# Attention scores from two float32r parts in 64-row strips instead of three bf16 parts in 128 rows, with operand stacks laid out through main memory

## What was changed

Queries and keys are split into two float32r parts. Their four products (32 rows) and two rows for the maximum fill a strip of 64 partitions, so that a pair of heads shares one stack, one head in each half; a score product reads the 64 rows of its head. The parts of a batch are written to a buffer in main memory, four times 256 KB for the queries and as much for the keys, and two transfers each on GpSimd's queue read them back into the strips. For the first batch SyncE's queue writes them, for the second GpSimd's. TensorE lays out the first three pairs. A unit of maxima is one query tile of both heads of a pair; the maxima run twelve units ahead of a step. Score tiles, transposed maxima and other small evacuations share a ring of three banks in one fixed order. Within a quarter of a step the order on TensorE is now tile, unit of maxima, two tiles, unit of maxima, tile, values. GpSimd runs its transfers, the splitting of the maxima and the staging of values in one order of its own. The products with the values stay float32.

```diff
...
-NSPLIT = 3
-
-PRODUCTS = sorted(((i, j) for i in range(NSPLIT) for j in range(NSPLIT)), key=sum)
-EARLY = sum(1 for i, j in PRODUCTS if i + j < NSPLIT)
-QK_ROWS = NSPLIT * NSPLIT * DH
-ROWS = QK_ROWS + NSPLIT
-FIRST = 3
-BLOCK = 32
-RING_FROM = 2
-LEAD = 7
-
-FIRST_ORDER = [(c, j) for js in ((0, 1), (2, 3)) for c in (0, 1) for j in js] + [(c, j) for c in (2, 3) for j in range(GH)]
-
-FIRST_OF_LAST = GH * (NT * (G - 2) + RING_FROM)
+PARTS = 2
+PAIRS = B * H // 2
+PB_PAIRS = H // 2
+SEP = 64
+BLOCK = 2 * PARTS * DH
+LAID = 3
+FILLED = PAIRS - 4
...
+
+def tiles_of(g):
+    return FIRST_ORDER if g == 0 else [(c, j) for c in range(NT) for j in range(GH)]
+
+
+TURNS = list(OPENING)
+for g in range(G):
+    for c, j in tiles_of(g):
+        TURNS += AHEAD_OF.get((g, c, j), []) + [("e", g, c, j)]
+TURN = {key: n for n, key in enumerate(TURNS)}
+RING = 3
 
...
         gate_hiddenT = sb("gate_hiddenT", [P, 2, FF])
         out_T = sb("out_T", [P, B, M, D])
...
-        pick_q = sb("pick_q", [P, BLOCK // DH, DH, GH], BF16)
-        pick_k = sb("pick_k", [P, NSPLIT, NSPLIT, BLOCK // DH, DH, GH], BF16)
-        Qst = sb("Qst", [P, B * H, L], BF16)
-        Kst = sb("Kst", [P, B * H, L], BF16)
-        Vaug = sb("Vaug", [P, G, NT, GH, DH + 1])
+        key_bias = sb("key_bias", [P, 1])
+        Qst = sb("Qst", [P, PAIRS, L], F32R)
+        Kst = sb("Kst", [P, PAIRS, L], F32R)
         Vst = sb("Vst", [P, NT, GH, VW])
         probs = sb("probs", [P, 2, GH, L])
-        maxes = sb("maxes", [P, 2, 2 * NT])
-        max_rest = sb("max_rest", [P, 2, 2 * NT])
-        max_split = sb("max_split", [P, 2, NSPLIT, 2 * NT], BF16)
-        max_rows = sb("max_rows", [NSPLIT * 2 * NT, 2, P], BF16)
+        maxes = sb("maxes", [P, 2, 2, NT])
...
-        def stack(queue, ready, b, o, n):
-            part = PRODUCTS[n][o]
-            queue.wait_ge(S[("qk_hi", "qk_mid", "qk_lo")[part]], 2 * b + o + 1)
-            queue.dma_start((Qst, Kst)[o][DH * n:DH * (n + 1), H * b:H * (b + 1), :], qk_split[:, o, b, part, :]
-                            ).then_inc(ready, 16)
-
-
-
+        def turn_over(engine, *key):
+            engine.wait_ge(S["ring_done"], TURN[key] + 1)
+
+        def source_of(b, o, part):
+            return parts[:, o, part, :].bitcast(F32) if b == 0 else parts_1[:, o, part, :]
+
+        def keep(queue, b, o, part):
+            queue.wait_ge(S[("qk_hi", "qk_lo")[part]], 2 * b + o + 1)
+            for term, of in enumerate(TERMS):
+                if of[o] == part:
+                    queue.dma_start(kept_rows[b, o, :, :, term].rearrange("i c a l -> (i c) a l"), source_of(b, o, part)
+                                    ).then_inc(kept[b][o], 16)
+
+        def stack_rows(queue, b, o):
+            first = LAID if b == 0 else 0
+            queue.wait_ge(kept[b][o], 16 * len(TERMS))
+            for i in range(2):
+                queue.dma_start((Qst, Kst)[o][SEP * i:SEP * i + BLOCK, PB_PAIRS * b + first:PB_PAIRS * (b + 1), :].bitcast(F32),
+                                kept_rows[b, o, i, :, :, first:].rearrange("c m a l -> (c m) a l")
+                                ).then_inc(stacked[b][o], 16)
...
+        def ring_bank(key):
+            return RING_BANK[TURN[key] % RING]
+
+        def ring_free(pe, key):
+            if TURN[key] >= RING:
+                pe.wait_ge(S["ring_done"], TURN[key] - RING + 1)
...
+            for part in range(PARTS):
                 for o in range(2):
-                    for n in (n for n in range(len(PRODUCTS)) if PRODUCTS[n][o] == part):
-                        stack(sp, S["stack_second"], 1, o, n)
-
-            def maxima_row(hq, u):
-                sp.wait_ge(S["m_evac"], hq + 1)
-                sp.dma_start(Qst[QK_ROWS:ROWS, bass.ds(2 * hq, 2), :], max_rows[:, u, :]).then_inc(m_row[u], 16)
-
-            for hq in range(4):
-                if hq == 2:
-                    second_stacks(0)
-                    second_stacks(1)
-                maxima_row(hq, hq % 2)
-            second_stacks(2)
-
-
-            with sp.Fori(2, B * H // 4) as i:
-                for u in range(2):
-                    maxima_row(2 * i + u, u)
...
+            def fill_stacks(first, end):
+                for to, value in ((Kst, -1.0), (Qst, 0.0)):
+                    pool.memset(to[:, first:end, :].rearrange("p a l -> p (a l)").bitcast(F32), value
+                                ).then_inc(S["stack_fill"], 1)
+
...
@@ -391,19 +390,15 @@
                     pool.tensor_tensor(shift[:, b, :], shift[:, b, :], lb, ALU.add).then_inc(S["shift_ready"], 1)
 
 
-            def split_max(hq, u, early=False):
-                mx, part, rest = maxes[:, u, :], max_split[:, u], max_rest[:, u, :]
-                pool.wait_ge(S["s_maxed"], 4 * hq + 4)
-                if not early:
-                    pool.wait_ge(S["m_tr"], hq - 1)
-                pool.tensor_tensor(part[:, 0, :], mx, zeros[:, :], ALU.add).then_inc(S["m_hi"], 1)
-                pool.wait_ge(S["m_hi"], hq + 1)
-                pool.tensor_tensor(rest, mx, part[:, 0, :], ALU.subtract).then_inc(S["m_rest"], 1)
-                pool.wait_ge(S["m_rest"], hq + 1)
-                pool.tensor_tensor(part[:, 1, :], rest, zeros[:, :], ALU.add).then_inc(S["m_mid"], 1)
-                pool.wait_ge(S["m_mid"], hq + 1)
-                pool.tensor_tensor(part[:, 2, :], rest, part[:, 1, :], ALU.subtract).then_inc(S["m_split"], 1)
-
+            def split_max(pair):
+                slot = pair % 2
+                mx, part = maxes[:, slot], max_split[:, slot]
+                pool.wait_ge(S["s_maxed"], 4 * pair + 4)
+                if pair >= 2:
+                    pool.wait_ge(S["ring_filled"], TURN["max", pair - 2] + 1)
+                pool.tensor_copy(part[:, :, 0, :].bitcast(F32R), mx).then_inc(S["m_hi"], 1)
+                pool.wait_ge(S["m_hi"], pair + 1)
+                pool.tensor_tensor(part[:, :, 1, :], mx, part[:, :, 0, :], ALU.subtract).then_inc(S["m_split"], 1)
 
             def stage_values(g, first=False):
                 for kc in range(NT):
...
+            def split_second():
+                for o in range(2):
+                    turn_over(pool, "qk", o)
+                    pool.tensor_copy(parts_1[:, o, 0, :].bitcast(F32R), qk_full[:, o, :]).then_inc(S["qk_hi"], 1)
+                    pool.wait_ge(S["qk_hi"], B + o + 1)
+                    pool.tensor_tensor(parts_1[:, o, 1, :], qk_full[:, o, :], parts_1[:, o, 0, :],
+                                       ALU.subtract).then_inc(S["qk_lo"], 1)
+                    keep(pool, 1, o, 0)
+                    keep(pool, 1, o, 1)
+
+            stack_rows(pool, 0, 0)
+            split_max(0)
+            stack_rows(pool, 0, 1)
+            pool.wait_ge(S["ring_filled"], TURN["x", LAID - 1, 1] + 1)
+            for o in range(2):
+                pool.wait_ge(kept[0][o], 16 * len(TERMS))
+            fill_stacks(FILLED, PAIRS)
+            split_max(1)
+            split_second()
+            pool.wait_ge(S["v_evac"], 1)
             stage_values(0, first=True)
-
-
-            def rest_of_second():
-                for o in range(2):
-                    pool.wait_ge(S["qk_full"], o + 1)
-                    pool.wait_ge(S["qk_hi"], B + o + 1)
-                    pool.wait_ge(S["qk_lo"], o + 1)
-                    pool.tensor_tensor(qk_rest[:, o, :], qk_full[:, o, :], qk_split[:, o, 1, 0, :], ALU.subtract
-                                       ).then_inc(S["qk_rest"], 1)
-
-            def last_of_second(o):
-                pool.wait_ge(S["qk_mid"], B + o + 1)
-                pool.tensor_tensor(qk_split[:, o, 1, 2, :], qk_rest[:, o, :], qk_split[:, o, 1, 1, :], ALU.subtract
-                                   ).then_inc(S["qk_lo"], 1)
-
-            split_max(0, 0, early=True)
-            rest_of_second()
-            split_max(1, 1, early=True)
-            last_of_second(0)
-            last_of_second(1)
             pool.wait_ge(S["ld_rows"], 16 * 4)
-            pool.wait_ge(S["rows_ready"], 2)
+            split_max(2)
+            stack_rows(pool, 1, 0)
+            stack_rows(pool, 1, 1)
+            turn_over(pool, "rows", 1)
             for b in range(B):
                 pool.tensor_tensor(shift[:, b, :], rows[:, b, 2, :], row_in[:, 4, :], ALU.add).then_inc(S["tanh_in"], 1)
-            pool.wait_ge(S["v_evac"], NT * B)
-            split_max(2, 0)
-            split_max(3, 1)
-            split_max(4, 0)
-            with pool.Fori(1, G - 2) as g:
-                step(g, 2)
-            step(G - 2, 1)
-            step(G - 1, 0)
+            split_max(3)
+            for g in range(1, G - 1):
+                stage_values(g)
+                split_max(2 * g + 2)
+                split_max(2 * g + 3)
+            stage_values(G - 1)
             last_scale_and_shift()
...
-            def lay_out(h):
-                to = (bank[2], bank[3]) if h == 0 else (bank[4], bank[5])
-                if h == 0:
```

(370 more changed lines are left out.)

427 lines of the change are left out of this document (145 added, 282 removed).

## The program it belongs to

```python
def _attention(x, W_q, W_k, W_v, W_o):
    b, l, dm = x.shape                 # 2, 512, 128
    d_head = dm // N_HEADS             # 8
    scale = sqrt(N_HEADS / dm)
    q, k, v = split(x @ W_q.T), split(x @ W_k.T), split(x @ W_v.T)
    attn = softmax(scale * einsum('bnqd,bnkd->bnqk', q, k), axis=-1)
    o = einsum('bnqk,bnkd->bnqd', attn, v)
    o = o.transpose(0, 2, 1, 3).reshape(b, l, dm)
    return o @ W_o.T
```

## Baseline

| | us |
|---|---|
| median of three runs (lowest to highest) | 247.03 (246.27 to 248.0) |
| span of the profiled execution | 246.5 |
| busy in that span: TensorE | 185.8 |
| VectorE | 150.9 |
| ScalarE | 136.1 |
| GpSimd | 66.7 |

### Profiler output for the unedited kernel

How to read it: one execution, slowest core, us unless ns; L and a number is a source line. 1 busy time by engine, 2 the same in 40 slices (tenths; PEclk the granted TensorE clock), 3 DMA queues, 4 the chain that set the end, 5 groups by cost and what they waited for, 6 DMA issues and landing times.

```text
span 246.5 us, 3779 instructions
## 1 busy us (share of the span) xinstructions
PE 185.8 (75%) x1071; PEld 83.9 (34%) x1071; DVE 150.9 (61%) x279; ACT 136.1 (55%) x298; POOL 66.7 (27%) x193
## 2 busy tenths in 40 slices
PE   0799699600058970059999999999999999999960
PEld 0366464200034310012223223223342467484530
DVE  2683757600019990017787878787679465249995
ACT  8024558600008660016767677767778655577992
POOL 8925624400006220001212121212117020401363
PEclk9999889955559996559999999999999999999995
DMA  5997019855510555555000000000000000000002
GB/s 192 343 380 269 0 27 104 65 60 61 62 12 14 63 63 61 60 63 62 6 4 1 5 1 1 1 1 1 1 1 4 0 3 0 0 1 0 0 4 85
DMA packets 9882, 12.82 MB, mean 52 GB/s; under 512 B 1738, under 2 KB 7370, under 8 KB 9866
## 3 DMA queue, kind: packets, MB, share of 16 engines
q1 hardware_dynamic: 9130, 11.70, 24.4%
q0 software_dynamic: 736, 0.92, 3.5%
HBM read 7.28 MB, written 0.52 MB: 32 GB/s over the span
## 4 chain that ended last, share of the span: by engine, by line
PE 57%; DMA 19%; DVE 9%; SPq 7%; ACT 4%; issue 2%; POOL 0%; DVEq 0%; ACTq 0%; POOLq 0%
PE bank L739 11%; PE bank L702 10%; PE bank L709 9%; DMA Kst<-qk_split 9%; DMA Qst<-max_rows 7%; SPq L215 6%; PE bank L962 6%; PE bank L845 5%; DMA hyper<-in_L_cond_Wdd 3%; PE bank L542 2%; PE bank L936 2%; PE bank L816 1%; DVE xnorm L1404 1%; PE bank L645 1%; ACT junk L1087 1%
## 5 line engine op out<-in xcount | busy, mean ns | idle before, releaser
L1449 DVE TENSOR_REDUCE maxes<-bank 128x2 f32<-128x1024 f32 x64 | 75.4, 1220 | 54.5 <-PE bank L702 53.9
L1221 ACT ACTIVATE probs<-bank 128x512 f32<-128x512 f32 x112 | 60.6, 595 | 38.4 <-PE bank L709 35.0
L702 PE MATMUL bank<-Kst,Qst 128*128 (+1 forms) x116 | 34.2, 392 | 40.9 <-DMA Kst<-qk_split 23.9
L739 PE MATMUL bank<-probs,Vst 128*32 128x512 f32 x256 | 35.0, 619 | 0.0
L709 PE MATMUL bank<-Qst,Kst 128*128 (+1 forms) x88 | 28.4, 390 | 0.1
L702 PEld LDWEIGHTS bank<-Kst,Qst 128*128 (+1 forms) x116 | 10.1, 99 | 52.5 <-issue 26.5
L399 POOL TENSOR_TENSOR max_split<-maxes,zeros 128x8 bf16<-128x8 f32 x16 | 3.2, 203 | 76.8 <-DVE maxes L1449 76.1
L709 PEld LDWEIGHTS bank<-Qst,Kst 128*128 (+1 forms) x88 | 7.9, 98 | 29.1 <-issue 20.9
L412 POOL COPY Vst<-Vaug 128x36 f32 (+1 forms) x32 | 6.6, 223 | 38.7 <-PE bank L739 37.6
L1131 ACT ACTIVATE Vaug<-bank 128x128 f32<-128x128 f32 x8 | 1.5, 278 | 25.4 <-PE bank L655 25.4
L962 PE MATMUL bank<-up_T,hT 128*128 128x512 f32 x32 | 14.9, 599 | 0.0
(11 more groups left out here) (211 smaller groups left out, 303.4 us busy)
## 6 DMA issues: line engine op xcount, KB each, us to landing
Qst<-qk_split SPq DMA_DIRECT2D x18, 128.0 KB
hyper<-in_L_cond_Wdd SPq DMA_DIRECT2D x4, 512.0 KB, 5.9
hyper<-in_L_cond_Wdu SPq DMA_DIRECT2D x4, 512.0 KB, 8.4
Kst<-qk_split SPq DMA_DIRECT2D x12, 128.0 KB
Kst<-qk_split POOLq DMA_DIRECT2D x6, 128.0 KB, 11.0
x_tok<-in_x SPq DMA_DIRECT2D x2, 256.0 KB, 9.6
up_nat<-in_L_cond_up_w SPq DMA_DIRECT2D x2, 256.0 KB, 7.2
out<-x SPq DMA_DIRECT2D x2, 256.0 KB, 2.0
```

The costliest lines, as they stand in the source:

```text
L702: mm = pe.matmul(S_BUF[u][:, (j % 2) * L:(j % 2 + 1) * L], q[:, j * P:(j + 1) * P], k, start=True, stop=True)
L739: mm = pe.matmul(OT_BANK[VW * j:VW * (j + 1), :], Vst[:, kc, j, :], probs[:, kc % 2, j, :], start=kc == 0, stop=kc == NT - 1, tile_positio ...
L1221: act.activation(probs[:, c % 2, j, :], scores, ACT.Exp, scale=ATTN_SCALE).then_inc(S["exp_done"], 1)
L1449: dve.tensor_reduce(maxes[:, slot, o:o + 2], S_BUF[u][:, :].rearrange("p (q k) -> p q k", k=L), AX_X, ALU.max).then_inc(S["s_maxed"], 1)
```

## Forecast, written ahead of the run

Two things were taken to bound the attention: waits for transfers, then TensorE's 28 quarter steps. Start 76 + quarter steps 77 + VectorE's chain 2 + tail 52.6 gave 208 us, range 196 to 228.

## On the chip

| | before, us | after, us |
|---|---|---|
| median of four executions (lowest to highest) | 246.65 (245.22 to 248.0) | 212.43 (211.5 to 214.19) |
| span of the profiled execution | 246.5 | 210.1 |
| busy in that span: TensorE | 185.8 | 179.5 |
| VectorE | 150.9 | 147.0 |
| ScalarE | 136.1 | 130.1 |

What follows compares the result with a forecast made beforehand.

Steps and rivals of the forecast that it cites:

- start of step 1: Attention's step 1, forecast near 76 us instead of 107.4: VectorE's pace gives 66 us, plus 10 us allowed for GpSimd.
- 28 quarter steps, with VectorE's chain at their end: Attention after step 1 starts: 2.75 us per quarter step, 77 us for 28, plus about 2 for the first projection's chain.
- tail after the last values: From the last values to the kernel's end: forecast unchanged at 52.6 us.
- The main cause, the earlier start: Before step 1: both long transfer waits, 21.67 and 18.18 us, removed, so step 1 starts near 76 instead of 107.4.
- the allowance for GpSimd: Before step 1: 10 us allowed for GpSimd's splits of maxima and staging of values standing behind transfers and landings.
- Cheap float32r products, with strips that overlap: Quarter steps: 512-column float32r products cost what bf16 ones do, two strips partly overlap; TensorE needs 2.3 to 2.7 us.
- The forecast alternative: Score products: float32r costs what float32 does, 8.7 us a quarter step, kernel near 374 us; slower in all 0.10.
- Its milder form: Score products: one record of twice the price each, kernel about 240 us; no chance of its own given.

## Review

### Why the prediction came out near the time, and where two of its terms were wrong

The prediction was 208 us, and 212.43 were measured; but two of its terms missed by about 10 us each, in opposite directions. That the sum came within some 2 us of the profiled span is luck.

| term | predicted, us | measured in the profiled execution, us |
|---|---|---|
| start of step 1 | 76 | 67.55 |
| 28 quarter steps, with VectorE's chain at their end | 77 + 2 | 90.0 |
| tail after the last values | 52.6 | 52.6 |
| sum | 208 | 210.1 |

**The main cause, the earlier start, was named rightly.** Step 1 begins at 67.55 us instead of 107.4. In the kernel before, the chain of waits held 21.67 us for the first batch's stacks and 18.18 us for a row of maxima behind the second batch's; after, the first wait is hidden and 3.67 us of TensorE are left of the second. The old stacks moved 57 to 60 GB/s, with 0.53 to 0.58 of the DMA engines busy; the trip through main memory moved 250 GB/s at 0.80 while the first batch's parts were written. Issuing the second batch's old stacks later, behind the rows of the fourth pair, did not help: the wait came back one step later, and that kernel took 257.7 us against 246.9. In the kernel before, these stacks move until about 119 us, and the exponentials of step 2, which waits for all of them, start at 122.2 us; so with their transfers as slow as this, a better place for the rows had some 3 us to gain there (an estimate from these two times). The speed of the transfers was at fault more than their place on the queue; that the rows now have a queue apart from the stacks was not tested by itself. In the changed kernel the stacks land near 48 us; made to need them after six units of maxima, as many as the kernel before had laid out, it waits 6.63 us for them and takes 215.4 us in the profiled execution, 219.6 by the median. The six further units that TensorE lays out are thus worth 3.5 to 7 us, and the larger part of the gain comes from stacks that land sooner.

The Trainium skill, "DMA: Bandwidth & Descriptors", section "Why a DMA increments its semaphore by 16 and not by 1", says that a transfer is spread over the largest number of engines, at most 16, that divides the outermost size on both its sides. A stack whose destination is 8 partitions is then on 8 engines, and the trace agrees with its shares of 0.53 and 0.58; the new writes have 16 rows on one side and 128 on the other, and show 0.80. That is 1.4 to 1.5 times the share for four times the GB/s, so the larger factor lies in the single piece: by the packets of these stretches (1062 in 16.4 us and 974 in 7.2 us) and their shares, an old piece of 0.92 KB held an engine 0.14 us and a new one of 1.84 KB 0.09 us (an estimate). Why the old pieces were slower, no run shows.

**The start was put 8.5 us too late: the first unit came earlier, and the allowance for GpSimd was too large.** The prediction took the first unit of maxima at 39 us, 24.4 us of VectorE for twenty units, 3 us of other work and 10 us for GpSimd's order. VectorE began the first unit at 35.5 us and ended the twentieth at 66.1, and step 1 started at 67.55: of the 13 us allowed beside the units, 7.7 were used, for any cause, and 3.5 us are the earlier first unit. What waits there is partly of another kind. TensorE stood 3.67 us for the rows of the third pair's maxima, 4 KB transfers beside 2 MB of stack reads. VectorE stood 2.36 us while two float32 products, the second batch's queries and keys, took 3.68 us at a granted clock of 0.55. With the reads moved behind the rows of the third and fourth pairs, the fourth pair's rows landed 1.74 us after their issue, step 1's wait was gone, and the kernel took 209.5 us.

**The quarter steps were put at 2.75 us and took 3.21 on average; this is the step that failed.** The prediction's engine times were right: VectorE's unit is 1.22 us, an exponential 0.60, the values 1.0, and an undisturbed quarter took 2.61 us. What it left out is the order of GpSimd inside a step. GpSimd staged the values of a step, the last of which wait for the last products of the step before, and only then split the next maxima, for whose transposition TensorE stands in order: 0.87 us, once in each step. A steady step took 11.76 us, against 11.0 predicted and 12.2 on average over steps 2 to 5 of the kernel before. With the split put ahead of the staging a step took 10.84 us and the kernel 205.3 us; of the 6.3 us between the profiled spans, 4.6 are in steps 2 to 6, and 2.4 are an earlier start of step 1 that this order does not explain. The prediction charged GpSimd's order to the start, where it was cheaper, and not to the steps, where it came every time.

Of the 11 us missed, 3.0 are in steps 2 to 5 (47.0 instead of 44). Step 1 took 14.9 us instead of 11, with a granted clock of 0.69 and then 0.50 between 65 and 75 us. Steps 6 and 7 took 28.0 us instead of 24; there the first projection's work stands between the products, but no run took it out, so its share stays open.

**Cheap float32r products, with strips that overlap, were forecast rightly and were worth little.** Two products of 512 columns in different strips took 0.23 us together. With every product on all 128 rows, two took 0.46 us, a step 13.14 us, and the kernel 217.7 us by the median (214.5 in the profiled execution): the overlap is worth 5.5 us over steps 2 to 5, and 3 to 5 us of the whole. The forecast alternative, that float32r products cost what float32 ones do, did not happen. Its milder form, one record of twice the price, was put at about 240 us; the prediction's own terms give more, 8 x 0.43 + 1.00 = 4.4 us for a quarter and about 255 us. The Trainium skill, "TensorE: Matmul & The Clock Gate", section "Part 3: Packing small matmuls — row/col tiling", says that products on different row groups of the array run at the same time. The trace agrees, with the 0.23 us just named.

**The tail was forecast unchanged, and was:** 52.6 us behind the last values in both kernels.

What stays open: ScalarE began the first part of the queries at 30.8 us instead of 33.55, 2.7 us earlier than in the kernel before, which is a part of the earlier start that no run isolated. Some of it comes and goes between executions: in the kernel before with its stacks reordered, a change that acts only later, it began at 31.9 us.

### What to carry to other kernels

When a transfer stands on the path, read the DMA share and the GB/s of the stretch before changing its place in a queue: stacks at 60 GB/s issued in another order only moved the wait, while stacks at 190 to 250 GB/s left 3.67 us of it. A small transfer that releases an engine should be issued ahead of large ones: 4 KB rows took 1.74 us alone, and beside 2 MB of reads they held TensorE 3.67 us. When an engine serves two others in one order, price that order in every step of the loop, not only at the start.

### What the runs showed of the hardware that was not expected

The granted clock differed between executions in a stretch where their kernels do the same. Between 42.8 and 46.6 us it was 0.55 in the changed kernel, near the lower of its two levels (1.2 and 2.4 GHz), and the two float32 products of the second batch's queries and keys took 3.68 us. With only the later reads of stacks moved, a change that acts from 55 us on, it was 1.00 there, and the same products took 1.98 us. So a few microseconds between two profiled spans need not be the change's.

This bears on the kernel without overlapping strips. Its steps 2 to 5 took 5.5 us more than those of the changed kernel, but its span grew by 2.6 us only (212.7 against 210.1). It had a granted clock of 1.00 between 42.8 and 46.6 us, and its first score of step 1 started at 64.99 us instead of 67.58. Step 1 then took as long in both, 14.7 and 14.6 us, with a granted clock of 1.00 between 65 and 75 us where the changed kernel has 0.69 and 0.50. That the longer products kept the clock up is not shown: in the kernel whose TensorE needs the first batch's stacks after six units instead of twelve, the products overlap, and the clock was 1.00 between 55 and 80 us.
